# Second layer's node stage of a graph network: two groups of seven node tiles in flight, or a pipeline of units of four tiles

### What does this kernel compute?

```python
h_local = elu((agg + x).reshape(n, 256) + gat_b)
h_local = _layer_norm(h_local, ln_local_g, ln_local_b)
h_attn = _layer_norm(x + y[inv], ln_global_g, ln_global_b)
gate = sigmoid(h_local @ wl.T + h_attn @ wg.T)
h = gate * h_local + (1.0 - gate) * h_attn
ff = relu(h @ ff1_w.T + ff1_b) @ ff2_w.T + ff2_b      # 256 -> 512 -> 256
return _layer_norm(h + ff, ln2_g, ln2_b)
...
x = _layernorm(x + layer_1(x), axis=-1)               # plain norm of the residual
```

### What does the change do?

`layer1_nodes` is rewritten and unrolled. There are 13 units: one tile first, then twelve units of four tiles. Rows `a`, `yg`, `s` and the blended tile `hT` have two buffers. A unit goes through four rounds: round i prepares unit i+1, gates unit i, runs the hidden layer and the sum of unit i-1, and finishes unit i-2.

- Both transposed inputs get gain and shift when ScalarE evacuates them (features are on the partitions there, so gain and shift are one number per partition). The gate's products are turned round: the weight is the stationary operand and 512 columns of nodes move. Gate and `hT` so have features on the partitions, and `h` is not transposed any more.
- The sigmoid becomes `0.5 * (1 + tanh(x / 2))`; the halves are in VectorE's blend. The elu is `max(exp(-relu(-x)) - 1, x)`.
- The residual `h` is added in TensorE's accumulation, by products of `hT` with the identity (two of 128 columns for each tile).
- The scaling of all four norms is done by ScalarE, one instruction for each tile and norm, with `rstd` and `-mean * rstd` as its scale and bias. VectorE computes `1 / (var + eps)` and `-mean`, ScalarE the root, GpSimd the product of both.
- Gathers take their index from `rank_i` itself and go two units ahead.

```diff
+UT = 4
+UNITS = [(0, T % UT)] * (T % UT > 0) + [(lo, UT) for lo in range(T % UT, T, UT)]
+NU = len(UNITS)
+class Norm:
+    def __init__(self, st, name, sets):
+        self.s6, self.mv = st.sb(f"{name}_s6", [P, sets, UT, 6]), st.sb(f"{name}_mv", [P, sets, UT, 2])
+        self.inv, self.less_mean, self.rstd, self.less = (st.sb(f"{name}_{x}", [P, sets, UT]) for x in ("inv", "less_mean", "rstd", "less"))
+        self.seen, self.rooted, self.offset_set, self.scaled = (st.sem(f"{name}_{x}") for x in ("seen", "rooted", "offset_set", "scaled"))
+    def stats(self, link, i_set, rows, n):
+        dve = link.eng
+        for i in range(n):
+            link.n += 1
+            dve.bn_stats(self.s6[:, i_set, i, :], rows[:, i, :]).then_inc(link.sem, 1)
+        dve.wait_ge(link.sem, link.n)
+        for i in range(n):
+            link.n += 1
+            dve.bn_aggr(self.mv[:, i_set, i, :], self.s6[:, i_set, i, :]).then_inc(link.sem, 1)
+    def inverse(self, link, u, n):
+        dve = link.eng
+        dve.wait_ge(link.sem, link.n)
+        if u >= 1:
+            dve.wait_ge(self.offset_set, u)
+        link(dve.tensor_scalar(self.inv[:, :, 0:n], self.mv[:, :, 0:n, 1], EPS, None, ALU.add))
+        link(dve.reciprocal(self.inv[:, :, 0:n], self.inv[:, :, 0:n]))
+        dve.tensor_scalar(self.less_mean[:, :, 0:n], self.mv[:, :, 0:n, 0], -1.0, None, ALU.mult).then_inc(self.seen, 1)
+    def root(self, act, u, n):
+        act.wait_ge(self.seen, u + 1)
+        if u >= 1:
+            act.wait_ge(self.scaled, u)
+        act.activation(self.rstd[:, :, 0:n], self.inv[:, :, 0:n], ACT.Sqrt).then_inc(self.rooted, 1)
+    def offset(self, pool, u, n):
+        pool.wait_ge(self.rooted, u + 1)
+        if u >= 1:
+            pool.wait_ge(self.scaled, u)
+        pool.tensor_tensor(self.less[:, :, 0:n], self.less_mean[:, :, 0:n], self.rstd[:, :, 0:n], ALU.mult).then_inc(self.offset_set, 1)
+    def scale(self, act, u, i_set, to, rows, n):
+        act.wait_ge(self.offset_set, u + 1)
+        for i in range(n):
+            last = act.activation(to[:, i, :], rows[:, i, :], ACT.Identity, scale=self.rstd[:, i_set, i:i + 1], bias=self.less[:, i_set, i:i + 1])
+        return last
...
@@ ScalarE
+                def exponential(u):
+                    x = e[:, 0:size(u), :]
+                    act.wait_ge(a_set, u + 1)
+                    if u >= 1:
+                        act.wait_ge(first.seen, u)
+                    act.activation(x, a[:, u % 2, 0:size(u), :], ACT.Relu, scale=-1.0).then_inc(neg_set, 1)
+                    act.wait_ge(neg_set, u + 1)
+                    act.activation(x, x, ACT.Exp, scale=-1.0).then_inc(e_set, 1)
+                def scale_first(u):
+                    first.scale(act, u, 0, a[:, u % 2, :, :], a[:, u % 2, :, :], size(u)).then_inc(local_set, 1)
+                    first.scale(act, u, 1, yg[:, u % 2, :, :], yg[:, u % 2, :, :], size(u)).then_inc(first.scaled, 1)
+                def move(u, j, to, gain, shift):
+                    act.wait_ge(turned, 2 * u + j + 1)
+                    if u >= 1:
+                        act.wait_ge(h_set, u)
+                    for k in range(KD):
+                        last = act.activation(to[:, k, 0:size(u), :], p_turn[:, k, 0:size(u), :], ACT.Identity,
+                                              scale=gain[:, k:k + 1], bias=shift[:, k:k + 1])
+                    last.then_inc(moved, 1)
+                def gates(u):
+                    act.wait_ge(gated, u + 1)
+                    if u >= 1:
+                        act.wait_ge(h_set, u)
+                    act.activation(gate[:, :, 0:size(u), :], p_gate[:, :, 0:size(u), :], ACT.Tanh, scale=0.5).then_inc(gate_set, 1)
+                def feed(u, m):
+                    act.wait_ge(f_made, u * MF + m + 1)
+                    if u >= 1:
+                        act.wait_ge(s_made, u)
+                    act.activation(rT[:, m, 0:size(u), :], p_f[m % 2][:, 0:size(u), :], ACT.Relu, bias=f1b[:, m:m + 1]).then_inc(f_set, 1)
+                def scale_second(u):
+                    x = s[:, u % 2, :, :]
+                    second.scale(act, u, 0, x, x, size(u)).then_inc(second.scaled, 1)
+                def scale_third(u):
+                    lo, n = UNITS[u]
+                    third.scale(act, u, 0, xr[:, lo:lo + n, :], s[:, u % 2, :, :], n).then_inc(third.scaled, 1)
+                act.wait_ge(weights, 16 * loads)
+                exponential(0)
+                first.root(act, 0, size(0))
+                scale_first(0)
+                for i in range(NU + 3):
+                    ahead, now, one, two, three = units(i, -1, 0, 1, 2, 3)
+                    if now is not None:
+                        move(now, 0, lT, cols["ln_local_g"], cols["ln_local_b"])
+                    if one is not None:
+                        feed(one, 0)
+                        feed(one, 1)
+                    if now is not None:
+                        move(now, 1, gT, cols["ln_global_g"], cols["ln_global_b"])
+                    if ahead is not None:
+                        exponential(ahead)
+                    if one is not None:
+                        feed(one, 2)
+                    if three is not None:
+                        third.root(act, three, size(three))
+                    if two is not None:
+                        second.root(act, two, size(two))
+                    if one is not None:
+                        feed(one, 3)
+                    if three is not None:
+                        scale_third(three)
+                    if two is not None:
+                        scale_second(two)
+                    if ahead is not None:
+                        first.root(act, ahead, size(ahead))
+                        scale_first(ahead)
+                    if now is not None:
+                        gates(now)
...
@@ TensorE
+                def turn(u, j, src, ready):
+                    pe.wait_ge(ready, u + 1)
+                    if u + j >= 1:
+                        pe.wait_ge(moved, 2 * u + j)
+                    for i in range(size(u)):
+                        for k in range(KD):
+                            last = pe.transpose(p_turn[:, k, i, :], src[:, u % 2, i, k * P:(k + 1) * P], c.ident[:, :])
+                    last.then_inc(turned, 1)
+                def gates(u):
+                    n = size(u)
+                    pe.wait_ge(moved, 2 * u + 2)
+                    if u >= 1:
+                        pe.wait_ge(gate_set, u)
+                    for m in range(KD):
+                        for j, (weight, x) in enumerate(((wl, lT), (wg, gT))):
+                            for k in range(KD):
+                                last = pe.matmul(p_gate[:, m, 0:n, :], weight[:, k, m * P:(m + 1) * P], x[:, k, 0:n, :],
+                                                 start=j + k == 0, stop=j + k == KD)
+                    last.then_inc(gated, 1)
+                def hidden(u, m):
+                    n = size(u)
+                    pe.wait_ge(h_set, u + 1)
+                    if u * MF + m >= 2:
+                        pe.wait_ge(f_set, u * MF + m - 1)
+                    for k in range(KD):
+                        last = pe.matmul(p_f[m % 2][:, 0:n, :], f1[:, k, m * P:(m + 1) * P], hT[:, u % 2, k, 0:n, :], start=k == 0, stop=k == KD - 1)
+                    last.then_inc(f_made, 1)
+                def sums(u):
+                    if u >= 1:
+                        pe.wait_ge(s_taken, u)
+                    for i in range(size(u)):
+                        for m in range(MF):
+                            pe.wait_ge(f_set, u * MF + m + 1)
+                            pe.matmul(p_s[:, i, :], rT[:, m, i, :], f2[:, m, :], start=m == 0, stop=False)
+                        for k in range(KD):
+                            last = pe.matmul(p_s[:, i, k * P:(k + 1) * P], hT[:, u % 2, k, i, :], c.ident[:, :], start=False, stop=k == KD - 1)
+                    last.then_inc(s_made, 1)
+                pe.wait_ge(weights, 16 * loads)
+                for i in range(NU + 1):
+                    now, one = units(i, 0, 1)
+                    if now is not None:
+                        turn(now, 0, a, local_set)
+                    if one is not None:
+                        hidden(one, 0)
+                        hidden(one, 1)
+                    if now is not None:
+                        turn(now, 1, yg, first.scaled)
+                    if one is not None:
+                        hidden(one, 2)
+                        hidden(one, 3)
+                    if now is not None:
+                        gates(now)
+                    if one is not None:
+                        sums(one)
...
@@ VectorE
+                link = Chain(dve, chain)
+                def local(u):
+                    lo, n = UNITS[u]
+                    x = a[:, u % 2, 0:n, :]
+                    if u >= 2:
+                        dve.wait_ge(turned, 2 * u - 3)
```

(133 more changed lines are left out.)

39 lines of the change are left out of this document (1 added, 38 removed).

### Where does the old version spend its time?

How to read it: one execution, slowest core, us unless ns; L and a number is a source line. 1 busy time by engine, 2 the same in 40 slices (tenths; PEclk the granted TensorE clock), 3 DMA queues, 4 the chain that set the end, 5 groups by cost and what they waited for, 6 DMA issues and landing times. The chain is left out here.

```text
span 8777.8 us, 111367 instructions
## 1 busy us (share of the span) xinstructions
PE 5217.7 (59%) x16913; PEld 3418.7 (39%) x16914; DVE 5857.5 (67%) x11845; ACT 3431.2 (39%) x10745; POOL 5893.3 (67%) x5946
## 2 busy tenths in 40 slices
PE   0033155656576776577775656666667777677775
PEld 0021044445232333344443444444445444445443
DVE  9989644445699999766666864444446666655556
ACT  0001033333444444588883210000048888533333
POOL 4777777776788888577772117777427777377775
PEclk9999977777777777777777878778877777777777
DMA  1021133333100000344551003333225555354444
GB/s 31 1 20 39 50 105 105 105 105 111 41 10 10 14 10 8 92 133 132 132 132 51 25 29 105 105 105 105 75 80 133 133 133 133 93 134 131 130 130 118
DMA packets 383968, 731.14 MB, mean 83 GB/s; under 512 B 137089, under 2 KB 205074, under 8 KB 383186
## 3 DMA queue, kind: packets, MB, share of 16 engines
q0 software_dynamic: 254432, 564.71, 24.1%
q1 hardware_dynamic: 129394, 164.96, 6.7%
HBM read 672.47 MB, written 56.81 MB: 83 GB/s over the span
## 5 line engine op out<-in xcount | busy, mean ns | idle before, releaser
L730 POOL DMA_INDIRECT pass_g<-tab,pass_stage x3328 | 3167.6, 952 | 1190.8 <-issue 1009.7
L751 PE MATMUL pass_agg<-pass_msg,pass_oh 128*128 128x260 f32 (+2 forms) x6656 | 2519.5, 545 | 725.9 <-ACT pass_msg L692 521.6
L813 DVE TENSOR_TENSOR acc<-acc,pass_agg 128x260 f32 (+2 forms) x4160 | 1762.8, 424 | 1528.5 <-PE pass_agg L751 1090.4
L751 PEld LDWEIGHTS pass_agg<-pass_msg,pass_oh 128*128 128x128 f32 x6656 | 1711.0, 273 | 1409.4 <-ACT pass_msg L692 483.7
L692 ACT ACTIVATE pass_msg<-pass_g,pass_msg 128x64 f32<-128x64 f32 (+1 forms) x7488 | 1954.0, 351 | 10.1
L161 POOL DMA_INDIRECT by_dst<-mamba_spay,mamba_sidx x782 | 1022.3, 1307 | 255.4 <-issue 228.0
L730 POOL DMA_INDIRECT pass_g<-table,pass_stage x832 | 786.6, 945 | 269.2 <-issue 253.1
L199 POOL DMA_INDIRECT by_src<-place_spay,place_sidx x782 | 750.5, 960 | 309.8 <-issue 237.8
L751 PE MATMUL pass_agg<-pass_g,pass_oh 128*128 128x258 f32 x1664 | 562.2, 510 | 402.0 <-DMA pass_g<-tab,pass_stage 381.8
L739 PE MATMUL pass_ed<-pass_edb,pass_ohT 128*128 x2520 | 340.8, 185 | 772.7 <-issue 679.0
L1274 PE MATMUL mamba_pY<-mamba_hC,ident 128*128 128x448 f32 x896 | 535.2, 733 | 352.4 <-DVE mamba_hC L1564 352.3
(11 more groups left out here) (322 smaller groups left out, 6283.5 us busy)
## 6 DMA issues: line engine op xcount, KB each, us to landing
pass_row<-local_rows SPq DMA_DIRECT2D x318, 256.0 KB, 3.6
pass_g<-tab,pass_stage POOLq DMA_INDIRECT x3328
pass_g<-table,pass_stage POOLq DMA_INDIRECT x832
tab<-acc SPq DMA_DIRECT2D x14, 910.0 KB, 4.3
by_src<-place_spay,place_sidx POOLq DMA_INDIRECT x782
by_dst<-mamba_spay,mamba_sidx POOLq DMA_INDIRECT x782
tab<-acc SPq DMA_DIRECT2D x7, 899.5 KB
place_x_in<-in_x_dram SPq DMA_DIRECT2D x7, 896.0 KB, 5.2
```

Of the source, the lines that this page charges most:

```text
L730: pool.indirect_dma_start(out=g[:, k, j, 0:gw], out_offset=None, in_=table, in_offset=bass.IndirectOffsetOnAxis(ap=stage[:, k, j:j + 1], a ...
L751: pe.matmul(p_agg[j % 4][:, 0:mw], oh[:, k, j, :], msg[:, k % MD, j, 0:mw], start=True, stop=True).then_inc(agg, 1)
L813: dve.tensor_tensor(acc[:, tid, 0:mw], acc[:, tid, 0:mw], p_agg[j % 4][:, 0:mw], ALU.add).then_inc(added, 1)
```

### What were the times without the change?

| | before |
|---|---|
| time, median of 3 | 8769.81 us |
| profiled execution | 8779.48 us, its span 8777.8 us |
| TensorE busy | 5217.7 us (59%) |
| VectorE busy | 5857.5 us (67%) |
| ScalarE busy | 3431.2 us (39%) |
| GpSimd busy | 5893.3 us (67%) |
| mean granted TensorE clock | 0.784 of full |
| first and last work of the touched stage | 4681.0 us, 5230.2 us |

### What happened to the run time?

Run time went down by 1.8%.

The changed kernel takes 8613.58 us (median of 4 runs, 8613.25 to 8620.19) beside 8773.2 us (median of 4 runs) for the kernel before: ratio 0.9819, 95% interval 0.9803 to 0.9834. It is 1.8% faster, by about 160 us.

A forecast was written before the change was run, and what follows sets the result against it. VectorE was taken to bound the stage before; after it, three nearly level engines and their order of waits. Twelve rounds of 33 us (396) plus about 50 make 446 us against 549, gain rounded to 110: 8660 us, between 8620 and 8710.

The forecast's parts named there:

- VectorE bounds the stage before: Stage before the change, 549 us: VectorE the bound, some 58 of 78.5 us a round its work, the rest idle.
- The work of each engine: One round of four tiles after the change: VectorE about 25 us, TensorE 26 us, ScalarE 22 to 24 us.
- the length of the round: Changed stage: chain of waits through blend and tanh gives about 31 us a round, 33 us with gaps; twelve are 396 us.
- 2 us for semaphore gaps: Round of the changed stage: semaphore gaps lengthen it from about 31 us to 33 us.
- The scalings were charged 0.585 us each: ScalarE's round in the changed stage: 16 scalings taken over at 0.585 us each, 9.4 us.
- "Two or three" table loads: ScalarE's round in the changed stage: two or three table loads of 1.28 us each.
- Filling and draining: Start and end of the changed stage: about 50 us on top of twelve rounds, 446 us in all.
- rounding the gain from 103 to 110 us: Whole stage: gain of 103 us rounded up to 110 us, since the one-tile unit fills quickly.
- The feared way: Changed stage: exposed hand-overs, TensorE at low clock, about 45 us a round, stage 590 us, whole 8811 us; slower had chance 0.02.

### Why was the prediction right in direction and too small in size?

**The main cause of the measured gain is the order of the units, made possible by less work for VectorE.** With all new instructions kept and only the order of before put back, the stage took 492.5 us instead of 379.3 us (549.2 us before the change), and the kernel 8727.05 us instead of 8613.58 us. The order is worth 113 us of the stage's 170 us, and 148 us (527.1 against 379.2) where the norms' scalings are on VectorE in both. The new instructions without it leave 57 us. The reverse holds too: a kernel in the new order that gives VectorE as much work as it had before (409.7 against 410.1 us busy) needs 441.4 us, 108 us less than before the change, and the last 62 us come only when gains and shifts of the first two norms leave VectorE. Both orders were compared with units of four tiles; what units of seven would have given was not run.

**"VectorE bounds the stage before" was half right.** The forecast counted 58 of 78.5 us in a round as VectorE's work and the rest as its idle time at the exponential and the roots. The 78.5 us are an average that contains the last group's drain, in which VectorE waits 33.9 us in one piece for the sums. A steady round was 71.8 us, with VectorE busy 58.6 us of it (82%) and waiting 11.2 us for ScalarE. So VectorE was the busiest engine, but its work alone did not set the round. With the old order put back, units of four and the scalings on VectorE, it had 28.7 us of work for four tiles instead of 33.5, and the round stayed at 41.0 us for four tiles; the stage was 22 us shorter than before, no more. There the engines wait for each other in turn: TensorE up to 8.0 us a round for the blend, ScalarE's tanh up to 8.6 us for the gate, VectorE up to 3.4 us for the sums and 4.8 us for GpSimd's product behind ScalarE's root. In the new order VectorE does bound: at 243 of 254 us busy a round is 28.9 us, and four more operations of 1.23 us in each make it 34.1 us.

**The work of each engine was sized well.** Forecast for a round of four tiles: VectorE 25 us, TensorE 26 us, ScalarE 22 to 24 us. Measured: VectorE 23.8 us (27.6 less waits of 1.5 and 2.3 us), TensorE 24.4 to 25.7 us (27.6 less 3.2 or 1.9 us). ScalarE is left by its waits of 3.9, 0.5, 1.0, 0.2, 1.2 and 1.3 us at about 19.6 us, which is 2.4 us under the forecast.

**The step that failed is the length of the round.** The forecast had the three engines nearly level and let the order of waits decide: the hidden layer waits for the blend, the blend for tanh, and tanh stands last in ScalarE's round behind the scalings. Followed through, this gave 31 us, and 2 us for semaphore gaps made it 33 us, twelve times 396 us. The measured round is 27.6 us, and over all rounds between first and last blend 27.1 us on average. The part behind the exponential has the forecast's order (through the scalings to tanh on ScalarE, 16.6 us, then the blend). The leg that closes the loop was not named in the forecast: from the blend over VectorE's taking of the sums and its local rows to the exponential, which waits 1.17 us for these rows; ScalarE's own leg, over the evacuation behind the blend, is shorter by that. These sizes were off:

- The scalings were charged 0.585 us each, the duration in the last stage's rows. Four in a row take 2.06 us, because they overlap by about 0.09 us: (2.06 - 0.585) / 3 = 0.49 us from start to start. Sixteen are 8.2 us instead of 9.4. The Trainium skill, "ScalarE: Activation LUTs", section "What ACT_TABLE_LOAD costs", says that consecutive activations overlap by about 93 ns; the trace agrees.
- "Two or three" table loads are two: for 13 units there are 15 at the roots, 13 at tanh and a single one at the exponential. The Trainium skill, "ScalarE: Activation LUTs", section "Table sets: the hidden batching unit", puts exp and tanh into one set. The trace agrees for exp and tanh here. The kernel before, with a sigmoid in place of tanh, had 26 loads in seven rounds.
- The 2 us for semaphore gaps were counted on top of a chain whose hand-overs mostly measure 0.03 to 0.15 us (for instance 4869.21 to 4869.24).

Together they are 3.2 us, or 4.5 us with a third load of 1.28 us, out of 33 - 27.1 = 5.9 us. The rest cannot be assigned, since the forecast does not list what its 31 us are made of. One term goes the other way: ScalarE waits 1.25 us a round for GpSimd's small product ahead of the first norm's scalings, and the forecast had put nothing there.

Rounds were thus 396 - 12 x 27.1 = 71 us too dear. Filling and draining were forecast at 50 us and are 45.7 + 35.4 - 27.1 = 54 us. The stage came out 67 us shorter than the sum of 446 us. Of that, 7 us were taken off by rounding the gain from 103 to 110 us. What lies outside the stage took 4 us back (5.3 us more behind it, 1.5 us less ahead of it). 6.5 us are the difference between the profiled executions (166.1 us apart) and the medians (159.6 us apart), and 3 us come from the kernel before, whose median is 8773.2 us with four runs and was 8769.8 us with three. That leaves the 46 us between 8660 and 8613.6 us.

**The feared way did not happen.** The forecast's slow case had TensorE idling at the hand-overs and falling to the low clock. It waits 1.3 to 3.2 us a round, and the stage's granted clock rose from 0.78 to 0.91, with TensorE's busy time down from 341.7 to 314.0 us although its products move the same number of columns. With the old order put back, TensorE waited 5.0 us a round for the blend, the clock was 0.87 and the busy time 351.4 us. The better clock goes with the new order here; how many of the 170 us it is was not isolated. The clock still fell for a moment in four of the twelve rounds: the first eight products of the hidden layer take 5.2 to 6.8 us there instead of 3.70 us, behind waits of 1.9 to 6.3 us, while in other rounds a wait of 3.2 us left the clock at its upper level (granted clock 0.69 from 4833.9 to 4839.4 us, 1.00 from 4862.0 to 4865.7 us).

**Moving the scalings to ScalarE did nothing for the time here.** Put back on VectorE in the new order, the kernel took 8613.17 us (8613.58 with them on ScalarE). The steady rounds cost 9.2 us more, the ends 9.3 us less. In the old order the same move is worth 35 us of the stage.

### What carries over to other kernels?

When three engines hand one group of data around, follow the chain from one blend to the next before counting busy time. Take the length of a round from one steady round, not from the stage divided by the rounds. If no engine is near 100%, spreading the units over more rounds, with two buffers at the hand-overs, can be worth more than instructions taken away (here 113 to 148 us against 22 to 57 us of the stage); work taken off the busiest engine pays once the order has brought that engine near 100%, and stops paying when another chain of the same length takes over. Size instructions in a row by their distance from start to start, not by the duration of one, and do not add a margin for gaps to a chain whose hand-overs the trace already shows.

### What did the runs show of the hardware that was not expected?

GpSimd's product on 128x4 or 128x8 elements takes 0.20 us in some rounds and 0.85 to 1.14 us in others. In the changed kernel the one ahead of the first norm's scalings takes a mean of 0.907 us and holds ScalarE for 13.2 us in the stage. The timelines show what goes with the long ones:

```profile
4873.35 1.41 DVE L1645 BATCH_NORM_STATS2 node_first_s<-node_a 128x6 f32<-128x256 f32 x4
...
4873.56 0.20 POOL L1670 TENSOR_TENSOR node_third_less<-node_third_less_mean,node_third_rstd 128x4 f32<-128x4 f32 x1 [15.99 <-ACT node_third_rstd L1664]
...
4878.11 1.22 DVE L1943 TENSOR_TENSOR node_s<-node_s,node_ln_g 128x1024 f32<-128x1024 f32 x1 [2.30 <-ACT node_s L1675]
...
4878.26 1.14 POOL L1670 TENSOR_TENSOR node_first_less<-node_first_less_mean,node_first_rstd 128x8 f32<-128x8 f32 x1 [4.35 <-ACT node_first_rstd L1664]
```

All 47 products of 0.85 us or more (of the changed kernel, of the one with two more buffers, of the one with the local rows first and of the one with the old order) start while VectorE runs an operation on two tensors in on-chip memory, and end 0.05 to 0.07 us after it. None of the 109 short ones of these kernels does so; they run beside statistics, beside the taking of sums, or with VectorE between operations. In the three kernels with the scalings on VectorE no product starts during such an operation, and all 117 take 0.19 to 0.38 us. So a product that starts then is held until VectorE's operation ends. In the changed kernel's steady round that is about 0.9 us on the path; an order that avoids it was not run.

ScalarE's scaling with two one-column operands (scale and bias) on 128x256 takes 0.585 us alone and 2.06 us for four in a row, against 1.38 us for four in a row on VectorE: VectorE does the sixteen of a round in 5.5 us, ScalarE in 8.2 us.
